# Thirteen early expert blocks and a reordered beginning in a fused AdaLN + RWKV + mixture-of-experts kernel

**Profile.** How to read it: one execution, slowest core, us unless ns; L and a number is a source line. 1 busy time by engine, 2 the same in 40 slices (tenths; PEclk the granted TensorE clock), 3 DMA queues, 4 the chain that set the end, 5 groups by cost and what they waited for, 6 DMA issues and landing times.

```text
span 352.4 us, 4864 instructions
## 1 busy us (share of the span) xinstructions
PE 268.3 (76%) x1220; PEld 162.4 (46%) x1220; DVE 238.3 (68%) x529; ACT 194.1 (55%) x442; POOL 211.3 (60%) x293
## 2 busy tenths in 40 slices
PE   3706355878786998989969699896019999999980
PEld 3502122424243564555636446664015666666650
DVE  4325898989997999998985643866004666666660
ACT  2545346677676977957755635542005665666640
POOL 3376578687698756677676454675302565665651
PEclk9975698999999899999999989999558999999996
DMA  6644494000373004023160602135953555555510
GB/s 181 186 119 130 133 290 165 2 0 0 97 260 106 17 0 144 22 86 104 49 192 24 216 30 97 69 121 189 318 168 113 167 156 163 171 154 167 160 38 22
DMA packets 34314, 42.54 MB, mean 121 GB/s; under 512 B 7552, under 2 KB 27392, under 8 KB 34032
## 3 DMA queue, kind: packets, MB, share of 16 engines
q1 hardware_dynamic: 30480, 31.24, 30.4%
q0 software_dynamic: 3552, 9.41, 7.4%
q10 hardware_dynamic: 256, 1.58, 1.4%
HBM read 24.59 MB, written 18.69 MB: 123 GB/s over the span
## 4 chain that ended last, share of the span: by engine, by line
PE 40%; DVE 21%; POOL 15%; issue 10%; DMA 7%; ACT 3%; SPq 1%; POOLq 0%; DVEq 0%; ACTq 0%
PE bank L1111 33%; DMA sorted_rows<-rows,slot_i 3%; PE bank L1456 3%; POOL sorted_rows L532 3%; DVE work L686 3%; DVE work L671 2%; DMA rows<-gb_rows 2%; PE bank L1115 2%; DVE work L667 2%; PE bank L1443 2%; POOL work L496 1%; DVE work L717 1%; POOL work L485 1%; DVE work L704 1%; DVE work L663 1%
## 5 line engine op out<-in xcount | busy, mean ns | idle before, releaser
L572 POOL DMA_INDIRECT out_t<-work x47 | 45.5, 969 | 49.1 <-DVE work L880 48.0
L869 DVE SCALAR_TENSOR_TENSOR work<-bank,work 128x256 f32<-128x256 f32 x47 | 22.7, 484 | 47.6 <-ACT work L1094 47.6
L1111 PE MATMUL bank<-up_experts,work 128*128 x94 | 49.9, 613 | 0.0
L532 POOL DMA_INDIRECT sorted_rows<-rows,slot_i x32 | 33.2, 1038 | 10.1 <-issue 6.0
L1094 ACT ACTIVATE work<-bank,work 128x256 f32<-128x256 f32 x47 | 22.3, 475 | 29.5 <-PE bank L1111 29.5
L1115 PE MATMUL bank<-ident,work 128*128 128x128 f32 x128 | 21.1, 289 | 22.9 <-ACT work L929 13.9
L1111 PE MATMUL bank<-work,Fv 128*128 128x512 f32 x64 | 34.1, 636 | 5.6 <-POOL work L496 5.6
L1115 PEld LDWEIGHTS bank<-ident,work 128*128 128x128 f32 x128 | 14.9, 146 | 39.2 <-issue 17.7
L1111 PE MATMUL bank<-work,Fk 128*128 128x512 f32 x64 | 30.7, 595 | 0.3 <-DVE work L713 0.3
L1111 PE MATMUL bank<-down_experts,work 128*128 x188 | 28.8, 276 | 0.1
L1443 PE MATMUL bank<-ident,work 128*128 128x128 f32 x47 | 13.3, 284 | 18.7 <-DMA work<-sorted_rows 18.7
(11 more groups left out here) (181 smaller groups left out, 695.0 us busy)
## 6 DMA issues: line engine op xcount, KB each, us to landing
work<-sorted_rows SPq DMA_DIRECT2D x47, 193.0 KB, 2.4
sorted_rows<-pad_row SPq DMA_DIRECT2D x7, 768.0 KB, 5.3
up_experts<-in_gate_up SPq DMA_DIRECT2D x2, 2048.0 KB, 11.0
work<-in_x SPq DMA_DIRECT2D x8, 256.0 KB, 3.4
work<-in_xT SPq DMA_DIRECT2D x8, 256.0 KB, 3.0
rows<-gb_rows SPq DMA_DIRECT2D x8, 256.0 KB, 2.8
sorted_rows<-sorted_rows ACTq DMA_DIRECT2D x8, 193.0 KB, 6.0
sorted_rows<-sorted_rows SPq DMA_DIRECT2D x8, 193.0 KB, 6.6
```

Of the source, the lines that this page charges most:

```text
L532: pool.indirect_dma_start(sorted_rows, bass.IndirectOffsetOnAxis(slot_i[:, n:n + 1], 0), rows[:, n, :], None).then_inc(B_out[b % 2].sem, 16)
L572: pool.indirect_dma_start(out_t, bass.IndirectOffsetOnAxis(number[q], 0), yb[q], None).then_inc(D_out[q].sem, 16)
L869: dve.scalar_tensor_tensor(acte[j % 2], bank[2 + j % 2][:, F:2 * F], xb[q][:, NUM + 1:NUM + 2], sge[j % 2], ALU.mult, ALU.mult).then_inc(D ...
L1111: return pe.matmul(out, w, x, start=start, stop=stop)
```

**Timings so far.**

| | us |
|---|---|
| median of 3 runs | 356.79 (353.71 to 359.25) |
| profiled execution, its own time | 354.21 |
| its span, first to last instruction | 352.4 |
| PE busy | 268.3 (76%) |
| DVE busy | 238.3 (68%) |
| POOL busy | 211.3 (60%) |
| ACT busy | 194.1 (55%) |
| mean granted TensorE clock | 0.918 |

**Computes.**

```python
mod = (silu(c) @ wmod).reshape(8, 6, 1, 128)
sa, ca, ga, sb, cb, gb = ...                     # gates: sign(g) * max(|g|, 0.25)
h = layernorm(x) * (1 + ca) + sa
# RWKV block: norm, token mix, k, v, r; a scan over 512 tokens; projection;
# norm, token mix, channel mix (relu squared, 512 wide), residual
x = x + ga * attn(h)
h = layernorm(x) * (1 + cb) + sb
logits = h @ w_router.T                          # 16 experts, top 1
scores = sigmoid(logits) * one_hot(argmax(logits))
expert_out = ((up * silu(gate)) @ down_proj[e])  # of score * h, per expert, 256 wide
shared = silu(h @ w_gate.T) * (h @ w_up.T) @ w_down.T
x = x + gb * (shared + expert_out.sum(axis=0))
```

**Change tried.**

**Early blocks.** Seven batches are 3584 tokens. Each of the 16 experts leaves at most 127 of them outside whole blocks, so at least 1552 lie in whole blocks: 12.1, that is 13 blocks that are complete for certain before the last batch (`EARLY`). Counts are kept after batch 6 and after batch 7 (`counts`). `early_table`, 14 VectorE operations behind `slots` of batch 6, gives expert and row of the first 13 blocks. `block_table` (still 13 operations, on 32 columns instead of 16) now lists first the whole blocks of the first seven batches, then the rest, and serves blocks 13 to 46.

SP loads the first 8 blocks when the last batch's projection, the early table and the scatters of batches 5 and 6 are done; then it issues its pads (they now wait for the full table, as ScalarE's do), then blocks 8 to 12, then waits for pads and the last scatter and loads the rest. TensorE waits for `B_early` instead of `B_table` ahead of the loop, and for `B_table` at block 13. The work buffers are carved in another order, so that the expert buffers lie only over tiles that are free by then.

**Beginning.** VectorE's constants become a function that is called in step 1 behind `norm1_stats(1)`. TensorE makes the first pair of modulation rows first. ScalarE copies that pair behind `norm1_rows(0)` and the other three behind `norm1_rows(1)`. The gate rows are made by TensorE behind `turn1(1)` and copied by ScalarE behind `x1(1)` (step 5). SP's two first `load_gb` move to its step 7.

```diff
+    EARLY = -(-((NB - 1) * T - E * (P - 1)) // P)
@@ SP
-            sp.wait_ge(K_gb.sem, K_gb.after(0))
-            load_gb(0)
-            load_gb(1)
             sp.wait_ge(K_pool.sem, K_pool.after(0))
...
                 if s == 5:
                     sp.wait_ge(K_rows.sem, K_rows.after(0))
-                    sp.wait_ge(K_gb.sem, K_gb.after(0))
+                    sp.wait_ge(K_dve.sem, K_dve.after(0))
...
+                if s == 7:
+                    sp.wait_ge(K_gb.sem, K_gb.after(0))
+                    load_gb(0)
+                    load_gb(1)
...
-            sp.wait_ge(L_pads.sem, L_pads.after(0))
-            sp.wait_ge(B_table.sem, B_table.after(0, 1))
-            for e in range(0, E, 2):
-                pad(sp, e).then_inc(B_pads_sp.sem, 16)
-            sp.wait_ge(B_table.sem, B_table.after(0))
-            sp.wait_ge(B_pads_sp.sem, B_pads_sp.after(0))
-            sp.wait_ge(B_pads_act.sem, B_pads_act.after(0))
-            for q in range(2):
-                sp.wait_ge(B_out[q].sem, B_out[q].after(NB // 2 - 1))
-            for j in range(NBLK):
...
+            sp.wait_ge(A_wo.sem, A_wo.after(NB - 1))
+            sp.wait_ge(B_early.sem, B_early.after(0))
+            for b in range(NB - 3, NB - 1):
+                sp.wait_ge(B_out[b % 2].sem, B_out[b % 2].after(b // 2))
+            for j in range(min(DEPTH, EARLY)):
+                load_block(j, early)
+            sp.wait_ge(L_pads.sem, L_pads.after(0))
+            sp.wait_ge(B_table.sem, B_table.after(0))
+            for e in range(0, E, 2):
+                pad(sp, e).then_inc(B_pads_sp.sem, 16)
+            for j in range(DEPTH, EARLY):
+                load_block(j, early)
+            sp.wait_ge(B_pads_sp.sem, B_pads_sp.after(0))
+            sp.wait_ge(B_pads_act.sem, B_pads_act.after(0))
+            sp.wait_ge(B_out[(NB - 1) % 2].sem, B_out[(NB - 1) % 2].after((NB - 1) // 2))
+            for j in range(EARLY, NBLK):
+                load_block(j, table)
@@ GpSimd
+            pool.memset(whole[:], 0.0).then_inc(S, 1)
+            pool.memset(apart[:], float(ROOM)).then_inc(S, 1)
+            pool.wait_ge(S, 8)
+            pool.memset(apart[:, E - 1:E], float((1 - E) * ROOM)).then_inc(S, 1)
@@ VectorE, slots(b)
+                if b >= NB - 2:
+                    dve.tensor_copy(counts[:, b - (NB - 2)], bank[bRK][:, NT * E:(NT + 1) * E]).then_inc(B_counts.sem, 1)
+                    dve.wait_ge(B_counts.sem, B_counts.after(b - (NB - 2)))
@@ VectorE, steps
                     slots(s - 10)
+                    if s - 10 == NB - 2:
+                        early_table()
                     if s - 10 == NB - 1:
                         block_table()
...
                     norm1_stats(s)
+                    if s == 1:
+                        constants()
@@ ScalarE, steps
                     norm1_rows(s - 3)
+                    if s - 3 == 0:
+                        modulation_rows(0)
+                    if s - 3 == 1:
+                        modulation_rows(1)
+                        modulation_rows(2)
+                        modulation_rows(3)
+                        act.wait_ge(K_dve.sem, K_dve.after(0))
...
                     x1(s - 4)
+                    if s - 4 == 1:
+                        gate_rows(0)
+                        gate_rows(1)
...
             act.wait_ge(L_pads.sem, L_pads.after(0))
-            act.wait_ge(B_table.sem, B_table.after(0, 1))
+            act.wait_ge(B_table.sem, B_table.after(0))
@@ TensorE
+            modulation_rows(0)
             for n in range(6):
                 last = mm(bank[0][:, n * NB:(n + 1) * NB], wmod[:, n * C:(n + 1) * C], sc[:])
             last.then_inc(K_pe.sem, 1)
+            for n in range(1, NB // 2):
+                modulation_rows(n)
...
                     turn1(s - 3)
+                    if s - 3 == 1:
+                        gate_rows()
...
                     project(s - 5)
+                    if s - 5 == 0:
+                        pe.wait_ge(K_gb.sem, K_gb.after(0))
...
-            pe.wait_ge(B_table.sem, B_table.after(0))
+            pe.wait_ge(B_early.sem, B_early.after(0))
...
+                if j == EARLY:
+                    pe.wait_ge(B_table.sem, B_table.after(0))
+                e = pe.value_load((early if j < EARLY else table)[j:j + 1, 0:1])
```

More of the change, by code:

```diff
@@ L79, in program @@
         block_id = sb("block_id", [P, 1])
-        ones_e = sb("ones_e", [P, E])
+        ones_e = sb("ones_e", [P, 2 * E])
+        counts = sb("counts", [P, 2, E])
         count_i = sb("count_i", [P, E], I32)
[L82 to L86, removed]
+        nblk = sb("nblk", [P, 2 * E])
+        whole = sb("whole", [P, 2 * E + 1])
+        apart = sb("apart", [P, 2 * E])
+        rise = sb("rise", [P, 2 * E])
+        bend = sb("bend", [P, 2 * E])
+        past = sb("past", [P, 2 * E])
+        skip = sb("skip", [P, 2 * E])
+        passed = sb("passed", [P, 4])
         pad_at = sb("pad_at", [1, E], I32)
+        early = sb("early", [P, 2], I32)
         table = sb("table", [P, 2], I32)
@@ L379, in _, with load_block @@
                     pad_rows(s - 6)
-            sp.wait_ge(L_pads.sem, L_pads.after(0))
-            sp.wait_ge(B_table.sem, B_table.after(0, 1))
-            for e in range(0, E, 2):
-                pad(sp, e).then_inc(B_pads_sp.sem, 16)
-            sp.wait_ge(B_table.sem, B_table.after(0))
-            sp.wait_ge(B_pads_sp.sem, B_pads_sp.after(0))
-            sp.wait_ge(B_pads_act.sem, B_pads_act.after(0))
-            for q in range(2):
-                sp.wait_ge(B_out[q].sem, B_out[q].after(NB // 2 - 1))
-            for j in range(NBLK):
+            def load_block(j, at):
                 q = j % DEPTH
-                at_row = nc.s_assert_within(sp.value_load(table[j:j + 1, 1:2]), 0, PADS + (SPARE - 1) * P,
-                                            skip_runtime_bounds_check_because="the table makes it as min(row, last)")
+                at_row = nc.s_assert_within(sp.value_load(at[j:j + 1, 1:2]), 0, PADS + (SPARE - 1) * P,
+                                            skip_runtime_bounds_check_because="the table's rows are in the rooms or in the blocks behind them")
                 if j >= DEPTH:
@@ L1119, in _, with modulation_rows @@
             pe.wait_ge(L_wmod.sem, L_wmod.after(0))
+            def modulation_rows(n):
+                for b in (2 * n, 2 * n + 1):
+                    last = mm(bank[1 + n][:, b % 2 * 2 * C:(b % 2 + 1) * 2 * C], sc_wide[:, b], wmod[:, 0:2 * C])
+                last.then_inc(K_pe.sem, 1)
+            modulation_rows(0)
             for n in range(6):
@@ L1129, in _ @@
             pe.wait_ge(K_dve.sem, K_dve.after(0))
-            for b in range(NB):
-                last = mm(bank[5 + b // NT][:, b % NT * C:(b % NT + 1) * C], modc[:, GB, b:b + 1].broadcast_to([P, P]), ident[:])
-                if b % NT == NT - 1:
-                    last.then_inc(K_gbm.sem, 1)
             pe.wait_ge(L_att.sem, L_att.after(0))
             pe.wait_ge(L_ffn.sem, L_ffn.after(0))
-            pe.wait_ge(L_small.sem, L_small.after(0))
             pe.wait_ge(L_shared.sem, L_shared.after(0))
-            pe.wait_ge(K_gb.sem, K_gb.after(0))
             def turn1(b):
@@ L1324, in rank @@
                 last = mm(by_tile(out), ones_bf[:], room_bf[:].rearrange("p (o e) -> p o e", o=1).broadcast_to([P, NT, E]), start=False)
[L1325 to L1326 removed]
+                if b >= NB - 2:
+                    last = mm(bank[bRK][:, NT * E:(NT + 1) * E], ones_bf[:], seen[:, (b + 1) % 2])
                 last.then_inc(A_rank.sem, 1)
```

173 lines of the change are left out of this document (97 added, 76 removed).

**After the run.** Faster: a run takes 4.0% less time than it did.

| | before | after |
|---|---|---|
| median of runs, us | 357.58 (353.71 to 359.25) | 342.14 (340.55 to 343.86) |
| ratio, 95% interval | | 0.9604 (0.9499 to 0.9709) |
| profiled execution, its own time | 354.21 | 341.04 |
| span | 352.4 | 339.3 |
| mean granted TensorE clock | 0.918 | 0.915 |

The profiled execution is 13.2 us shorter than that of before.

The account below looks back on a forecast made before the run. Bounds: queued small work before the first batch, full VectorE in the steady part, an 18 us compute hole, then 47 constant-pace blocks. 354.2 - 5.5 - 9.4 = 339.3 us, or 341.9 from the median; middle 340.5, range 335.5 to 348.

Parts of the forecast that it names:

- A to D and half of E: Chance of over 2% faster: as summed 0.55, engines share 0.14, front lost 0.15, more 0.08, half of unshrunk hole's 0.05; 0.93.
- The beginning, -5.5 us: Queue before the first batch: batch 0's second normalization starts at 18.3 instead of 23.85 us, 5.5 us earlier.
- the constants: VectorE's constants, run behind batch 1's statistics, cost 4.72 us, from 9.9 to 14.6 us.
- I let the 5.5 us run through: After batch 0's second normalization the order of work is unchanged, so the 5.5 us gain carries through.
- rival D: More than summed: gate matmuls keep TensorE's clock up or GpSimd waits less; 1 to 4 us more, 337; chance 0.08.
- Costed at nothing: Fill phase: 16 gate matmuls, two ScalarE copies and gate-row loads cost nothing; without cover at most 4.0 us on TensorE.
- Rival C: Early gain lost: new gate matmuls and copies sit on the path (4.0 + 1.2 us); 346 us; chance 0.15.
- The early table: Fourteen VectorE operations at batch 6: 2.4 us, net delay 0.4 us plus 0.2 for a copy of the counts.
- What comes last in the hole: Before the expert loop: ScalarE's pads (8.26 us), not the load, set first gate/up matmul: 253.9 instead of 263.29, 9.4 us earlier.
- The rest of the loop: 47 expert blocks at a constant 1.635 us each: length stays, only the start counts; slow first blocks cost the same.
- Block 8 and block 13 hidden: Expert loop: block 8's load costs nothing, or up to 2 us behind SP's pads; block 13's has 3 us to spare.
- The rule against it (the shared DMA engines): Before the expert loop, all queues' transfers share 16 engines, full at 0.96: worst-case gain 6.4 instead of 9.4 us.

Follow-up runs that it names:

- the split constants: Changed kernel with VectorE's constants cut in two, those needing only the small vectors run in step 0: median 341.62 us, ratio 0.9591.
- The new beginning alone: Kernel before with only the new beginning, its table, pads and loads kept: median 351.03 us, ratio 0.9844.
- ScalarE's pads moved: Changed kernel with ScalarE's eight pads issued by GpSimd behind its last scatter: median 343.71 us.

**Why the prediction was right.**

Forecast were 340.5 us and a range of 335.5 to 348; measured were 342.14. By its own sum (354.2 - 5.5 - 9.4 = 339.3) the profiled execution should have taken 339.3 us; it took 341.04. The mechanism of each part was right, and both gains were forecast 0.8 to 0.9 us too large. That the median came so near is in part luck: the same kernel once more had a median of 346.75 us, still within the range, by the clock that was granted between the two marks. Two figures of the forecast's chances don't add up: A to D and half of E give 0.945, not 0.93, and 2 us less to 1 us more on each part, on either basis, give 337.3 to 345.9 us and not 336.5 to 343.5.

- *The beginning, -5.5 us:* -4.7. x, statistics, GpSimd and ScalarE came as forecast, within 0.9 us, early rather than late. The term that was mis-sized is the constants: 4.72 us taken from rows in which GpSimd stood still, 6.79 us in their new place beside its modulation. The 2.1 us are the two held operations. The forecast had seen that VectorE's queue comes last here, and the split constants confirm it (second statistics 1.25 us earlier).
- *"I let the 5.5 us run through":* true of the order of work, and of the profile of after: the distance to before is 4.69 us at the first reciprocal and 5.35 at the last base. The new beginning alone has 4.93 at the first and 1.43 at the second. In between, the clock moves the batches' end by more than the whole term, for and against (rival D named the mechanism, as a small one).
- *Costed at nothing* (gate matmuls, gate copies, the two loads): they took 1.95 us of TensorE and 1.07 of ScalarE, and the next reciprocals kept their 4.7 us. Right. Rival C is out.
- *The early table:* 3.24 us instead of 2.4, by two slow operations, one of them beside GpSimd's scaling; it delayed batch 6's base by 1.3 us instead of 0.6, and the last base by 0.9.
- *What comes last in the hole:* ScalarE's pads, as forecast. From the last base to the first gate/up matmul 10.26 us instead of 18.74: -8.5, forecast -9.4. With ScalarE's pads moved the first copy came 4.3 us after the base instead of 9.9. The term that was off is their 8.26 us: they took 9.17 beside SP's loads.
- *The rest of the loop:* 89.8 us from the first gate/up matmul to the end instead of 89.1. The first down matmul came 5.85 us after it instead of 5.19, with TensorE longer at half clock.
- *Block 8 and block 13 hidden:* both right in the kernel after, but "nothing to pay" at block 8 rested on ScalarE's lateness. With that gone, TensorE waits 2.7 us for its row.
- *The rule against it (the shared DMA engines):* it gave 6.4 instead of 9.4, and 8.5 were measured. The 9.17 us of ScalarE's pads and the 1.0 us per load of SP (forecast 0.83) fit it; the first rows still landed in time.

The terms as measured: 4.7 at the front, 0.65 between (clock, less the early table), 8.5 in the hole, -0.7 in the loop: 13.2 us, the difference of the spans.

**What to carry to other kernels.**

When work is started earlier, ask each queue what stands ahead of the first instruction, then ask the same for the next queue: here ScalarE's pads hid SP's pads, all pads on GpSimd stood ahead of the output scatters and of block 13's load, and only an order that spread them gained. A transfer that is free to go should not stand in a queue behind one that waits. And before a front is shortened by a microsecond, look at short idle times of TensorE: removing two of them was worth 4.6 us here, and the half clock that followed such times in one execution and not in another was worth 7.2 us. Two profiles of one kernel differed by 8 us, so a term of a microsecond has to be read between marks, not from the span.

**What the runs showed of the hardware.**

- A VectorE operation of 8 elements per partition, 0.17 us long elsewhere, took 1.12 to 1.27 us when it started beside a GpSimd operation of 128x512 on two SBUF tiles (1.28 us), and ended with it. It was one for each such GpSimd operation in the two kernels shown, whichever instruction it was: the held one fills the time to GpSimd's end. L645 (0.17 us), which overlaps L489 as well, had started 0.02 us before it. The Trainium skill (GPSIMD Engine Reference, 1. Specifications) says that GpSimd shares its SBUF interfaces with VectorE, with contention for VectorE instructions in a 2-port mode or with two SBUF inputs; L643 and L646, with one SBUF input, were held too. Which mode they ran in, no run here shows.
- With identical instructions, six executions had their last base at 239.20 to 247.34 us; between 239.20 and 247.22, 7.2 us are three stretches of the same 21 matmuls at half clock in one and full clock in the other.
- The DMA engines moved 381 GB/s at a share of 1.03 while loads, pads and scatters overlapped; each pad's issue then took 1.15 us of ScalarE's queue instead of 1.03.
